# One program for the routing and the expert loop of a two-layer tower, with its constants made earlier and its one-hots shared with POOL

### Which function is being tuned?

```python
def reference(x, ...):
    h = _L0_tok_ref(L0_tok_A, L0_tok_B, x, L0_tok_log_dt, 512)
    h = h + _L0_attn_ref(_layernorm(h, axis=-1), ...)    # a ternary MLP
    h = h + _L0_ffn_ref(_layernorm(h, axis=-1), ...)     # an MLP with 4-bit weights
    h = h + _L1_attn_ref(_layernorm(h, axis=-1), ...)    # attention in a window of 128
    h = h + _L1_ffn_ref(_layernorm(h, axis=-1), L1_ffn_wg, L1_ffn_w1, L1_ffn_w2)
    return h

def _L1_ffn_ref(x, wg, w1, w2):
    ...                                                  # T = 2048, H = 512, N_EXPERTS = 8, TOP_K = 2
    logits = xt @ wg.T
    scores = jax.nn.softmax(logits, axis=-1)
    topk_w, topk_i = jax.lax.top_k(scores, TOP_K)
    topk_w = topk_w / (jnp.sum(topk_w, axis=-1, keepdims=True) + EPS)
    C = C.at[jnp.arange(T)[:, None], topk_i].add(topk_w)

    def step(acc, inputs):
        w1e, w2e, ce = inputs
        a, b = jnp.split(xt @ w1e, 2, axis=-1)           # w1e is 512 x 704
        y = jax.nn.silu(a) * b @ w2e                     # w2e is 352 x 512
        return (acc + ce[:, None] * y, None)
    out, _ = jax.lax.scan(step, out0, (w1, w2, C.T))
    ...
```

### Which lines change?

The routing and the expert loop become one program, so no end of a program stands between the map and the first gather. The routing's constants (a triangle and ones for the prefix sums, lane numbers, token ids, small count tables) are loaded and prepared in the attention program, in two buffers that the weight chunks had used and that now outlive it; the lane numbers come from one matmul into a PSUM bank of that program. In the routing, one of the three products `spread_to` is made by POOL, the other two by VectorE; `at_pos` is made by 40 compares of the 128 lane numbers with a per-partition scalar in place of five compares of 1024 elements; TensorE starts the map's matmuls when both engines are done with `spread_to`. Behind the map's matmuls come at once the token ids, on which POOL's gathers wait, then the weights, and then the tables, on which TensorE's loop and the loads of the second experts wait. Two memsets of the loop's `hT` come ahead of the routing. The routing's large buffers lie in buffers of the loop (its gathers' `xb`, `other1`, `other2`, `sl`, `hid`, a pair of PSUM banks `up`).

```diff
+class RouteConstants:
+
+
+    NE, TILES, WIDE = 8, 16, 768
+
+    def __init__(self, nc, both):
+        NE, TILES = self.NE, self.TILES
+        self.both = both
+        self.consts = both[:, 0, 0:128 + NE + 40]
+        second = both[:, 1, :]
+        self.lanes, self.tri, self.ones = (second[:, 64 * i:64 * i + 64].bitcast(F16) for i in range(3))
+        self.tiles_h = second[:, 192:212].bitcast(F16)
+        self.ids, self.above, self.unit_down = second[:, 216:216 + TILES], second[:, 232:233], second[:, 240:248]
+        self.earlier = second[:, 248:248 + (NE + 1) * NE].rearrange("p (s e) -> p s e", e=NE)
+        self.count_up, self.down = self.consts[:, 128 + NE:128 + NE + 40], self.consts[:, 128:128 + NE]
+        self.arrived, self.step, self.counted, self.turned, self.kept = (nc.alloc_semaphore(name=f"k_{n}") for n in ("arrived", "step", "counted", "turned", "kept"))
...
+    ROUTE_LOAD, ROUTE_PREPARE, ROUTE_COUNT, ROUTE_KEEP = max(TAIL["c_store"]) + 1, max(TAIL["a_o_low"]), max(TAIL["a_out"]), max(TAIL["r_norm"])
...
-    raw = two("w_raw", [128, experts.WIDE])
+    raw = [route.both[:, p, :] for p in range(2)]
...
+            if s == ROUTE_LOAD:
+                sp.wait_ge(c_low, CHUNKS)
+                sp.dma_start(route.consts, route_in).then_inc(route.arrived, 16)
...
+        def route_constants():
+            dve.wait_ge(route.arrived, 16)
+            V.memset(route.ones, 1.0)
+            V.tensor_copy(route.tri, route.consts[:, 0:128]).then_inc(route.step, 1)
+            V.tensor_tensor(route.earlier, spread(route.count_up[:, 0:NE + 1], NE),
+                            route.count_up[:, 0:NE].rearrange("p (o e) -> p o e", o=1).to_broadcast([128, NE + 1, NE]), ALU.is_gt)
+            V.tensor_copy(route.tiles_h, route.count_up)
+            V.tensor_scalar(route.unit_down, route.count_up[:, 0:8], -1.0, 7.0, ALU.mult, ALU.add)
+            V.reduce_sum(route.above, route.consts[:, 0:128], axis=AX.X).then_inc(route.counted, 1)
+            dve.wait_ge(route.counted, 1)
+            V.tensor_scalar(route.above, route.above, -1.0, 128.0, ALU.mult, ALU.add).then_inc(route.counted, 1)
+            dve.wait_ge(route.counted, 2)
+            V.tensor_scalar(route.ids, route.count_up[:, 0:TILES], 128.0, route.above, ALU.mult, ALU.add).then_inc(route.counted, 1)
+
+        def route_lanes():
+            dve.wait_ge(route.turned, 1)
+            V.tensor_copy(route.lanes, gate_ps[:, 0:128]).then_inc(route.kept, 1)
...
+            if s == ROUTE_PREPARE:
+                route_constants()
...
+            if s == ROUTE_KEEP:
+                route_lanes()
...
+            if s == ROUTE_COUNT:
+                pe.wait_ge(route.step, 1)
+                pe.wait_ge(silu_done, KF * NB)
+                nc.tensor.matmul(gate_ps[:, 0:128], route.ones, route.tri, start=True, stop=True).then_inc(route.turned, 1)
...
-        @block.sync
-        def _(sp):
-            sp.dma_start(consts[:, :], consts_in).then_inc(cst_in, 16)
-            sp.dma_start(w2[1][:, :], experts.w2[1]).then_inc(experts.landed, 16)
-
-        @block.scalar
-        def _(act):
+        place, map_ps = up[1][:, 0, :], up[1][:, 1, :]
+        at_pos = other1_all[:, 0:PLACED * 128].rearrange("p (j n) -> p j n", n=128)
+        at_tile = other2_all[:, 0:PLACED * N].rearrange("p (j n) -> p j n", n=N)
+        spread_to = xb_all[:, 0:PLACED * 3 * N].rearrange("p (j v n) -> p j v n", v=3, n=N)
+        both, mine = (ap[:, 0:2 * TILES * NE].rearrange("p (i t e) -> p i t e", i=2, e=NE) for ap in (sl[0], hid[0]))
+        ge = hid[1][:, 0:N * NE].rearrange("p (n e) -> p n e", e=NE)
+
+        def route_scalar(act):
             act.wait_ge(dst, 2)
             nc.scalar.activation(ex[:, :, :], dd[:, :, :], ACT.Exp, scale=1.0 / UNIT).then_inc(exped, 1)
 
-        @block.tensor
-        def _(pe):
-            pe.wait_ge(ones_ready, 2)
-            nc.tensor.matmul(map_ps[:, 0:128], ones[:, :], tri[:, :], start=True, stop=True).then_inc(lanes_done, 1)
-
+        def route_gpsimd(pool):
+            pool.wait_ge(tiled, 1)
+            nc.gpsimd.tensor_tensor(spread_to[:, :, 0, :], at_tile[:, :, :], spread(values[:, 0, :], N), ALU.mult).then_inc(pool_ready, 1)
+
+        def route_tensor(pe):
             pe.wait_ge(chosen, 1)
-            nc.tensor.matmul(place[:, 0:(TILES + 1) * NE], tri[:, :], member[:, :, :].rearrange("p t e -> p (t e)"), start=True, stop=False)
+            nc.tensor.matmul(place[:, 0:(TILES + 1) * NE], tri, member[:, :, :].rearrange("p t e -> p (t e)"), start=True, stop=False)
             for t in range(TILES):
-                last = nc.tensor.matmul(place[:, (t + 1) * NE:(TILES + 1) * NE], ones[:, :], member[:, t:t + 1, :].to_broadcast([128, TILES - t, NE]),
+                last = nc.tensor.matmul(place[:, (t + 1) * NE:(TILES + 1) * NE], ones, member[:, t:t + 1, :].to_broadcast([128, TILES - t, NE]),
                                         start=False, stop=(t == TILES - 1))
             last.then_inc(counted, 1)
+            pe.wait_ge(spread_ready, 1)
+            pe.wait_ge(pool_ready, 1)
             for j in range(PLACED):
                 if j % 8 == 0:
                     pe.wait_ge(at_ready, j // 8 + 1)
                 last = nc.tensor.matmul(map_ps[:, 0:3 * N], at_pos[:, j, :], spread_to[:, j, :, :].rearrange("p v s -> p (v s)"), start=(j == 0), stop=(j == PLACED - 1))
             last.then_inc(mapped, 1)
...
+        over = lambda ap, n: ap.rearrange("p (o s) -> p o s", o=1).to_broadcast([128, n, ap.shape[1]])
+
+        def route_vector(dve):
             nc.vector.memset(member[:, TILES, :], 0.0)
             nc.vector.memset(values[:, 1:3, 2 * TILES:PLACED], 0.0)
-            dve.wait_ge(cst_in, 16)
-            nc.vector.tensor_copy(tri[:, :], consts[:, 0:128]).then_inc(ones_ready, 1)
-            count_up = consts[:, 128 + NE:128 + NE + 40]
-            nc.vector.tensor_tensor(earlier[:, :, :], spread(count_up[:, 0:NE + 1], NE),
-                                    count_up[:, 0:NE].rearrange("p (o e) -> p o e", o=1).to_broadcast([128, NE + 1, NE]), ALU.is_gt)
-            nc.vector.reduce_sum(above[:, :], consts[:, 0:128], axis=AX.X).then_inc(counted_up, 1)
-            dve.wait_ge(counted_up, 1)
-            nc.vector.tensor_scalar(above[:, :], above[:, :], -1.0, 128.0, ALU.mult, ALU.add).then_inc(counted_up, 1)
-            dve.wait_ge(counted_up, 2)
-            nc.vector.tensor_scalar(ids[:, :], count_up[:, 0:TILES], 128.0, above[:, :], ALU.mult, ALU.add).then_inc(counted_up, 1)
-            nc.vector.tensor_copy(tiles_h[:, :], count_up[:, 0:N])
-            nc.vector.tensor_scalar(unit_down[:, :], count_up[:, 0:2 * MIXED], -1.0, 2.0 * MIXED - 1.0, ALU.mult, ALU.add)
-            dve.wait_ge(lanes_done, 1)
-            nc.vector.tensor_copy(lanes[:, :], map_ps[:, 0:128]).then_inc(counted_up, 1)
-            dve.wait_ge(counted_up, 4)
+            nc.vector.memset(hT[0][F - 256:128, :, :], 0.0)
+            nc.vector.memset(hT[1][F - 256:128, :, :], 0.0).then_inc(cleared, 1)
             V = nc.vector
...
-            V.tensor_copy(tile_h[:, :], tile_of[:, :])
-            link(V.tensor_copy(pos_h[:, :], pos_of[:, :]))
-            over = lambda ap, n: ap.rearrange("p (o s) -> p o s", o=1).to_broadcast([128, n, ap.shape[1]])
-            link(V.tensor_tensor(at_tile[:, :, :], over(tiles_h[:, :], PLACED), spread(tile_h[:, :], N), ALU.is_equal))
-            for v in range(3):
-                V.tensor_tensor(spread_to[:, :, v, :], at_tile[:, :, :], spread(values[:, v, :], N), ALU.mult)
-            for q in range(PLACED // 8):
-                part = slice(8 * q, 8 * q + 8)
-                V.tensor_tensor(at_pos[:, part, :], over(lanes[:, :], 8), spread(pos_h[:, part], 128), ALU.is_equal).then_inc(at_ready, 1)
-
-            V.tensor_tensor(lone_at[:, :, :], each(alone[:, 0:NE], 2 * MIXED), spread(unit_down[:, :], NE), ALU.is_equal)
+            V.tensor_copy(pos_f[:, :], pos_of[:, :]).then_inc(placed, 1)
+            link(V.tensor_copy(tile_h[:, :], tile_of[:, :]))
+            V.tensor_tensor(at_tile[:, :, :], over(tiles_h, PLACED), spread(tile_h[:, :], N), ALU.is_equal).then_inc(tiled, 1)
+            dve.wait_ge(tiled, 1)
+            for v in range(1, 3):
+                last = V.tensor_tensor(spread_to[:, :, v, :], at_tile[:, :, :], spread(values[:, v, :], N), ALU.mult)
+            last.then_inc(spread_ready, 1)
+            dve.wait_ge(placed, 1)
+            for j in range(PLACED):
+                last = V.tensor_scalar(at_pos[:, j, :], lanes, pos_f[:, j:j + 1], None, ALU.is_equal)
+                if j % 8 == 7:
+                    last.then_inc(at_ready, 1)
+            dve.wait_ge(mapped, 1)
+            link(V.tensor_scalar(gap[:, :], map_ps[:, 0:N], 0.0, ids[:, 0:1], ALU.is_equal, ALU.mult))
+            V.scalar_tensor_tensor(token[:, :], map_ps[:, 0:N], -1.0, gap[:, :], ALU.add, ALU.add).then_inc(token_ready, 1)
```

(118 more changed lines are left out.)

### What did one profiled run look like?

The page is one execution under the profiler, slowest core; times in us unless marked ns, Lnnn a source line. Parts: engine busy times, 40 slices in busy tenths (PEclk is TensorE's granted clock), DMA queues, the critical chain, the costliest instruction groups (busy, mean ns, idle before and its releaser), DMA issues. The chain is left out here.

```text
span 1458.6 us, 25552 instructions
## 1 busy us (share of the span) xinstructions
PE 1276.5 (88%) x8748; PEld 824.3 (57%) x8748; DVE 806.6 (55%) x1805; ACT 672.6 (46%) x1275; POOL 522.2 (36%) x577
## 2 busy tenths in 40 slices
PE   4989989989848997599999999999998519999994
PEld 4978969879724443244455555554555315666662
DVE  2576557775739995324557656677466372222221
ACT  2666546755627775132344444355424203444441
POOL 2131221401128775122435344454245112444342
PEclk9899899997979999699999999999998759999997
DMA  8236235242132222232233333535017423555543
GB/s 181 73 95 158 71 100 124 81 123 64 59 94 73 87 80 72 69 112 91 65 95 123 102 116 120 171 124 168 33 44 314 185 112 99 141 127 108 144 78 40
DMA packets 98430, 157.26 MB, mean 108 GB/s; under 512 B 26784, under 2 KB 56992, under 8 KB 97696
## 3 DMA queue, kind: packets, MB, share of 16 engines
q1 hardware_dynamic: 89776, 122.43, 27.9%
q0 software_dynamic: 8128, 18.88, 7.0%
q10 hardware_dynamic: 432, 14.68, 2.4%
HBM read 111.91 MB, written 44.04 MB: 107 GB/s over the span
## 5 line engine op out<-in xcount | busy, mean ns | idle before, releaser
L355 PE MATMUL t_pp<-t_px,t_tr 128*128 128x128 f32 (+7 forms) x1408 | 208.3, 297 | 5.1 <-ACT t_tr L232 2.0
L355 PEld LDWEIGHTS t_pp<-t_px,t_tr 128*128 128x128 f32 x1408 | 189.8, 210 | 27.4 <-issue 19.2
L230 ACT COPY t_tr<-t_tt 64x512 f32<-64x512 f32 x176 | 101.8, 578 | 113.8 <-PE t_tt L322 110.0
L1997 PE MATMUL e_up<-f_arena,e_xTt 128*128 (+1 forms) x576 | 136.6, 316 | 4.4 <-ACT e_xTt L2055 4.4
L1531 PE MATMUL f_gate<-w_arena,f_arena 128*128 128x512 f16 x528 | 123.2, 384 | 1.4 <-DVE w_arena L1152 1.4
L1531 PE MATMUL f_up<-w_arena,f_arena 128*128 128x512 f16 x528 | 121.2, 379 | 0.9 <-DVE f_o L1166 0.9
L2090 DVE SCALAR_TENSOR_TENSOR e_hid<-e_up,e_sl 128x352 f32<-128x352 f32 x36 | 18.9, 525 | 177.3 <-PE e_up L1997 158.0
L322 PE MATMUL t_tt<-t_ident,t_px 128*64 128x128 f32 x704 | 112.9, 286 | 0.0
L1970 POOL DMA_INDIRECT out_dram<-e_y,e_token x36 | 56.4, 1566 | 127.6 <-ACT e_y L2065 66.1
L1316 POOL TENSOR_TENSOR w_arena<-f_hid,w_arena 128x512 f16<-128x512 f32 x44 | 52.0, 1182 | 130.4 <-ACT w_arena L1407 130.4
L1997 PE MATMUL e_up<-w_arena,e_xTt 128*128 (+1 forms) x288 | 91.0, 316 | 0.0
(11 more groups left out here) (321 smaller groups left out, 2720.2 us busy)
## 6 DMA issues: line engine op xcount, KB each, us to landing
a_raw<-in_ternary_in SPq DMA_DIRECT2D x48, 352.0 KB, 3.2
w_raw<-in_w SPq DMA_DIRECT2D x32, 352.0 KB, 3.2
w_part<-w_part SPq DMA_DIRECT2D x64, 176.0 KB, 1.9
f_words<-in_fp_words SPq DMA_DIRECT2D x24, 352.0 KB, 2.9
w_arena<-h SPq DMA_DIRECT2D x32, 256.0 KB, 3.2
w_part<-w_part SPq DMA_DIRECT2D x48, 128.0 KB, 1.8
f_arena<-w_part ACTq DMA_DIRECT2D x1, 5632.0 KB, 17.7
w_arena<-w_part ACTq DMA_DIRECT2D x1, 5632.0 KB, 31.3
```

What stands on the lines that cost most here:

```text
L230: nc.scalar.copy(tr[0:64, hs, :], tt[s][0:64, :, :])
L355: last = nc.tensor.matmul(o, left, right, start=True, stop=True)
L1997: last = nc.tensor.matmul(up[p][own, half, 0:F], xT[p][:, xpart * KD + k, own], w1[wp][:, bass.ds(w + at, F)], start=(n == 0), stop=(n == ...
```

### How fast was the old version?

| | us |
|---|---|
| time, median of 3 runs (lowest, highest) | 1467.62 (1464.58, 1472.41) |
| time of the profiled execution | 1460.4 |
| its span | 1458.6 |
| TensorE busy (matmuls) | 1276.5 (88%) |
| VectorE busy | 806.6 (55%) |
| ScalarE busy | 672.6 (46%) |
| POOL busy | 522.2 (36%) |

### What did the forecast say?

The prediction took one VectorE chain between attention program and expert loop as the bound; constants -2.2, tables and border -2.8, POOL product +1.0, compares +0.3 gave -3.7 us from 1467.6. It forecast 1463.5 us, range 1457 to 1469.

### Did it help?

Run time stayed within half a per cent, down by 0.34%.

| | before | with the change |
|---|---|---|
| time, median of 20 runs (lowest, highest), us | 1467.63 (1462.81, 1472.41) | 1462.22 (1457.21, 1472.1) |
| time of the profiled execution, its span, us | 1460.4, 1458.6 | 1459.76, 1457.9 |

The ratio of the times is 0.9966, 95% interval 0.9953 to 0.9979. That is 5.0 us less, between 3.1 and 6.9 (0.34% of 1467.63 us, interval 0.21% to 0.47%). The profiled execution of the kernel before, 1460.4 us, was shorter than all of its 20 runs.

A forecast was written before the change was run, and what follows sets the result against it.

The forecast's parts named there:

- That the chain bounds this stretch and the loop behind it moves along with it: Between attention program and expert loop: one VectorE chain bounds; its gain or loss shifts the end by the same amount.
- no transfer is awaited there: Between attention program and expert loop: TensorE idles at half clock and nothing waits for a transfer.
- Constants, 2.2 us off the chain: Start of routing: 3.15 us before the first reduction move to the attention program; four memsets, about 0.9 us, replace them.
- Tables behind the gathers and no program border, 2.8 us: Map's end to first gather: about 4.0 us shrinks to about 1.2; the tables run while the gather lands.
- One of the three products with the one-hots, moved to POOL, loses about 1 us: Routing's one-hots: 4.79 us on VectorE becomes 5.5 to 6 us, since POOL and VectorE nearly exclude each other.
- Forty small compares cost 0.3 us more than five wide ones: Routing's `at_pos`: forty compares at an estimated 0.15 us each, 6 us against 5.75 for five wide ones.
- The sum: Whole kernel: -2.2 - 2.8 + 1.0 + 0.3 = -3.7 us, a quarter of a per cent of 1467.6 us.
- The way to a slower kernel: Routing's one-hots lose 8 us, total slower by 3 us, 1470.6 us; chance of slower 0.07.

### Why the time fell by a third of a per cent, and where the prediction was right and wrong

The kernel became faster by 5.0 us (3.1 to 6.9) because VectorE's chain between the attention program and the expert loop, on which everything waits, became 3.68 us shorter in the profile: 40.95 to 37.27 us from the last copy of the logits to the first matmul of the loop. Two things took 5.31 us out of it. The routing's constants, now prepared in the attention program, left the chain (2.15 us). The tables, which say where each tile's weights begin, now come behind the token ids on which the first gather waits, and no end of a program lies between (3.16 us). The one-hots, the 0/1 matrices whose product is the map from the loop's slots to tokens, put 1.66 back, and small pieces sum to -0.03. The part of the 5.0 us beyond 3.68 is within the interval and is not explained by anything in the trace.

The prediction gave 1463.5 us, between 1457 and 1469; the measured median is 1462.22. Its steps one by one:

- *That the chain bounds this stretch and the loop behind it moves along with it* was right, to within what the loop itself varies. The rest of the span, from the loop's first matmul to the end, took 255.2 us before and after, and 254.9 to 257.0 us over eight profiled versions. In the stretch TensorE's granted clock was 0.50, the lower of its two levels (1.2 GHz), in both kernels. The words that no transfer is awaited there were wrong. In the timeline of the kernel before VectorE waits 1.55 us for the load of the constants, and TensorE waits for the first gather, which had started at 1197.35 us:

```profile
1165.72 0.23 DVE L1798 CAST e_tri<-e_consts 128x128 f16<-128x128 f32 x1 [1.55 <-DMA e_consts<-in_route]
...
1201.20 1.01 PE L1988 MATMUL e_xpt<-r_identh,e_xb 128*128 128x128 f16 x8 [7.83 <-DMA e_xb<-token_rows,e_token]
```

- *Constants, 2.2 us off the chain* was right: the time from the last logits to the first reduction fell from 4.69 to 2.54 us. About half of the 3.15 us of constants work in the kernel before was that wait for their load. With the constants prepared in the routing again it was 4.79 us, and the attention program was no shorter (488.0 us against 487.9). In the changed kernel they run where VectorE waits for TensorE anyway:

```profile
1153.35 0.17 DVE L1283 MEMSET r_route<- 128x128 f16 x1
...
1154.31 0.23 DVE L1293 TENSOR_SCALAR r_route<-r_route 128x16 f32<-128x16 f32 x1
...
1157.46 0.69 DVE L1261 SCALAR_TENSOR_TENSOR s_o<-s_d,f_o 128x512 f32<-128x512 f32 x1 [2.91 <-PE s_d L1677]
```

  These lines of the timeline are the first and the last of the preparation, and VectorE's next operation: 2.91 us of idle time are still left ahead of it, ended by TensorE.

  One part of this step was left on the chain. Two of the four operations that now stand ahead of the first reduction clear the loop's `hT` and need 0.82 us (1167.13 to 1167.95); before, they ran at the head of the loop's program, where the first gather did not wait for them. The timelines of the changed kernel and of the kernel before:

```profile
1167.13 0.38 DVE L1860 MEMSET e_hT<- 32x384 uint32 x1
1167.54 0.38 DVE L1861 MEMSET e_hT<- 32x384 uint32 x1
```

```profile
1196.71 0.38 DVE L2082 MEMSET e_hT<- 32x384 uint32 x1 [0.64 <-PEq L1725]
1197.12 0.38 DVE L2083 MEMSET e_hT<- 32x384 uint32 x1
```

  From these rows some 0.8 us more could be had by putting them behind the token ids again. That is an estimate; no run tried it.
- *Tables behind the gathers and no program border, 2.8 us* was right in its cause and somewhat small: 3.16 us. From the end of the map to the first gather 0.83 us are left, where 1.2 had been estimated. With the tables alone put back ahead of the map's results, the gather came 2.92 us behind the map, so the order of the tables is worth 2.09 us. The rest, 1.07 us, falls to the end of the program by subtraction, and the timelines bear it out. In the kernel before, 1.29 us pass from the end of the token ids (1196.06 us) to the first gather (1197.35 us), and what ended POOL's idle time is POOL's own sequencer (POOLq); in the changed kernel 0.30 us pass (1196.50 to 1196.80), 0.99 less, and the token ids ended it. This is the operation in the kernel before:

```profile
1195.88 0.18 DVE L1909 SCALAR_TENSOR_TENSOR e_token<-e_map,e_gap 128x36 int32<-128x36 f32 x1
```

- *One of the three products with the one-hots, moved to POOL, loses about 1 us* was right: 0.83 us. VectorE needed 5.63 us for two products beside POOL's, and 4.80 us for all three without it. The reason given, that the two engines nearly exclude each other here, is shown by the run that put VectorE's products behind POOL's: POOL's took 2.60 us alone and 4.07 beside VectorE, VectorE's second took 1.65 us alone and 4.05 beside POOL, and one after the other they finished only 0.34 us later. The times in the changed kernel's timeline fit turns of whole operations:

```profile
1182.93 4.07 POOL L1838 TENSOR_TENSOR e_xb<-e_other,e_values 128x1440 f16<-128x1440 f16 x1 [20.23 <-DVE e_other L1933]
1184.46 4.05 DVE L1936 TENSOR_TENSOR e_xb<-e_other,e_values 128x1440 f16<-128x1440 f16 x1
```

  VectorE's first product runs undisturbed from 1182.88 us and its second could start at 1184.46; POOL, which had started at 1182.93, ends at 1187.00, which is 1184.4 plus its 2.60 us; VectorE's second ends at 1188.51, 1.5 us later. The Trainium skill, page "SBUF — State Buffer", section "Who interferes with whom", says that VectorE and GpSimd (POOL) share a pair of SBUF ports by an exclusive lock, and that a VectorE operation with two inputs in SBUF contends with a GpSimd operation that reads SBUF. The trace agrees: of POOL's 2.60 us VectorE lost 2.40 (5.63 less 3.23).

  The prediction had read the exclusion from a 640-element product of VectorE in the attention program that took 1.76 us beside POOL and "should cost 0.7". The view of that line in the kernel before (min/median/max ns) has 0.82 us as the median, so the loss there was 0.94 us of POOL's 1.15, and the reading stands:

```profile
L1207 DVE TENSOR_TENSOR s_nrm<-s_xc,s_rf x16: 809/824/1815, 710.7 to 1128.5; 128x640 f32<-128x640 f32 x16
```

- *Forty small compares cost 0.3 us more than five wide ones* was the term that was mis-sized. It is 0.83 us: 6.58 us against 5.75, with as much at the end of the map's matmuls, which follow the compares in groups of eight. The step that failed is the estimate of 0.15 us for each, for which the prediction named no row. The compares follow each other at 0.163 us (the fortieth starts at 1194.77 us, 39 intervals and 6.34 us behind the first). With the wide compares alone put back they took 5.75 us in the same buffer. The Trainium skill, page "VectorE: DVE Perf Modes", section "The TRN2 errata — SBUF-src ops pay a fixed extra latency per instruction", says that VectorE's operations on SBUF pay a fixed cost per instruction, and advises tiles of at least 512 elements. The trace agrees in direction, with 1.27 ns per element in compares of 128 and 1.12 in those of 1024; but these differ in form as well as in length, and no run separates the two.
- *The sum*, -3.7 us, agrees with the -3.68 of the profile, and that closeness is luck, since the terms' errors offset each other: 0.36 us more gained at the tables, 0.53 more lost at the compares, 0.17 less lost at POOL. The forecast itself, 1463.5 us, lies 0.4 below what this sum gives (1467.6 less 3.7 is 1463.9); the prediction does not say why.
- *The way to a slower kernel* (POOL and VectorE exclude each other fully, and each compare costs 0.3 us) came true in its first half only, and that half costs less than feared because POOL's product is 2.60 us and not 3.2.

With both parts of the one-hots undone and the rest of the change kept, the stretch was 35.73 us: sharing the one-hots and splitting the compares gave back 1.5 us of what the other parts gained.

### What carries over to other kernels?

Before an elementwise operation is moved to POOL to relieve VectorE, look in the trace for a place where the two already overlap on SBUF operands: if VectorE's operation there is longer by nearly POOL's time, as it was here, the move buys nothing, and it costs the difference between POOL's time and VectorE's for the same work (here 2.60 against 1.65 us, of which 0.83 was lost). In a chain of dependent stages, ask which result releases the next transfer: work that only the stage after that transfer needs belongs behind its issue, where 3.1 us of tables (1196.74 to 1199.88 us) cost nothing. Constants belong into idle time of the same engine in an earlier program, which the idle times in the trace show.

### What was not expected?

The same first program, the token mixer, ended between 404.0 and 415.2 us (start of its last product) in eight profiled executions, a spread of 11 us that lies wholly outside the change, while VectorE's operations in the routing stretch repeated within 0.02 us: 6.58 us in four profiles and 6.59 in a fifth for the forty compares, and 5.62 or 5.63 us for two products beside POOL. The piece from the first gather to the loop's first matmul, which waits for that transfer, varied more, from 5.87 to 6.04 us. The attention program took 491 us, 3 us more than in the other profiles, with the tables moved ahead and with the two engines in turn, for which nothing in those edits is a reason. The traces show where it went: TensorE's granted clock was 0.69 from 1020 to 1030 us in the first of these, and 0.89 and 0.77 in the two stretches of 10 us from 1020 to 1040 us in the second, while in the other six profiles it was 1.00 from 1000 to 1100 us. By these numbers some 3 us were lost there (an estimate). What lowered the clock stays open.

POOL's product in half precision took 1.8 ns per element (2.60 us for 1440), less than the 2.2 ns of its operation of 512 elements on single-precision inputs that had served as the estimate.
